# Slot layer of a decoder: alpha of two sequences in one tile, output product on two row halves, logits beside h in one PSUM bank

### What is the reference?

```python
NUM_SLOTS = 64
TOP_K = 8
def _forward(x, slot_init, slot_scale, w1, b1, w2, b2, gru_wih, gru_whh, gru_bih, gru_bhh, wv, bv, wo, bo, tau):
    S = jnp.broadcast_to((slot_init * slot_scale)[None], (Bn, Sn, D)).astype(x.dtype)
    slot_mean = S.mean(axis=1, keepdims=True)
    ctx = jnp.concatenate([x, jnp.broadcast_to(slot_mean, x.shape)], axis=-1)
    h = jax.nn.gelu(ctx @ w1.T + b1, approximate=False)
    route_logits = (h @ w2.T + b2) / (jnp.abs(tau) + 0.1)
    topk_vals, topk_idx = jax.lax.top_k(route_logits, TOP_K)
    topk_w = jax.nn.softmax(topk_vals, axis=-1)
    alpha = jnp.sum(topk_w[..., None] * jax.nn.one_hot(topk_idx, Sn, dtype=x.dtype), axis=-2)
    slot_input = jnp.einsum('bts,btd->bsd', alpha, x)
    slot_wsum = alpha.sum(axis=1) + 1e-08
    gi = (slot_input / slot_wsum[..., None]).reshape(Bn * Sn, D)
...
    S_new = h_new.reshape(Bn, Sn, D)     # h_new: a GRU step of the slots on gi
    slot_values = S_new @ wv.T + bv
    out = jnp.einsum('bts,bsd->btd', alpha, slot_values)
    return out @ wo.T + bo
```

### Which lines change?

Alpha of both sequences lies in one tile, sequence 0 in columns 0 to 63 and sequence 1 in columns 64 to 127, without zeros. It is turned by one transpose in place of two, and the copy takes 128 columns in place of 256. The turned alpha has the slots of sequence 0 on rows 0 to 63 and those of sequence 1 on rows 64 to 127; the output product is one matmul on each half of the rows, and the two write different PSUM banks. To have the banks, the logits go to the bank of the hidden product, which gets one wait more (for the logits of the pair before to be read out), and the slot inputs move to another bank. A semaphore increment on TensorE stands ahead of the output product, and the memset of alpha goes.

```diff
--- before.py
+++ after.py
@@ -104,7 +104,7 @@
             with ExitStack() as scope:
                 cross_attention(nc, scope, sem, a, score_banks, bank, x_sb, ident, ident_bf, cross, slot_weights)
             with ExitStack() as scope:
-                slots(nc, scope, sem, a, out, bank, x_sb, ident, cross, slot_weights)
+                slots(nc, scope, sem, a, out, score_banks, bank, x_sb, ident, cross, slot_weights)
 
 
 class SlotWeights:
@@ -1770,7 +1770,7 @@
             pairs(pool, step, TAIL, ahead=1)
 
 
-def slots(nc, scope, sem, a, out, bank, x_sb, ident, cross, w):
+def slots(nc, scope, sem, a, out, score_banks, bank, x_sb, ident, cross, w):
 
     def sb(name, shape, dt=F32):
         return scope.enter_context(nc.sbuf_tensor(name, shape, dt))
@@ -1799,9 +1799,8 @@
     chosen = sb("chosen", [128, 2, SLOTS])
     chosen_sum = sb("chosen_sum", [128, 2])
     chosen_inv = sb("chosen_inv", [128, 2])
-    alpha_all = sb("alpha", [128, 2, 2, PS])
-    alpha = [alpha_all[:, i, :, :] for i in range(2)]
-    alpha_t = [sb(f"alpha_t{i}", [128, 2, 128]) for i in range(4)]
+    alpha = [sb(f"alpha{i}", [128, PS]) for i in range(2)]
+    alpha_t = [sb(f"alpha_t{i}", [PS, 128]) for i in range(4)]
     w_sum = sb("w_sum", [128, 1])
     w_inv = sb("w_inv", [128, 1])
     gi = sb("gi", [128, D])
@@ -1820,8 +1819,9 @@
     y = [sb(f"y{i}", [128, 2, D]) for i in range(2)]
 
     set_up, dve_turn = sem("f_set_up"), sem("f_dve_turn")
-    tr_bank, hid_bank, logit_bank, in_bank, gate_bank, new_bank, out_bank = (
-        bank[0], bank[1], bank[2], bank[3], bank[4:6], bank[6], bank[7])
+    tr_bank, hid_bank, logit_bank, in_bank, gate_bank, new_bank = (
+        bank[0], bank[1][:, 0:PT], bank[1][:, PT:PT + 2 * SLOTS], bank[7], bank[4:6], bank[6])
+    alphaT_bank, out_banks = bank[2], score_banks[:, 2:4, 0:D]
 
     def s(name):
         return sem(f"f_{name}")
@@ -1865,7 +1865,7 @@
                 wait(pe, giT_ready, at.count(1, 0))
                 for tt in range(2):
                     half = slice(SLOTS * tt, SLOTS * tt + SLOTS)
-                    mm = pe.matmul(in_bank[half, 0:XW], alpha[at.par][:, tt, half], xn[at.off % BY][:, tt, :],
+                    mm = pe.matmul(in_bank[half, 0:XW], alpha[at.par][:, half], xn[at.off % BY][:, tt, :],
                                    start=True, stop=True, skip_group_check=True)
                 mm.then_inc(in_filled, 1)
 
@@ -1889,8 +1889,9 @@
             def hidden(at):
                 pe.wait_ge(xnT_ready, at.count(1, 1))
                 wait(pe, hid_ready, at.count(1, 0))
+                wait(pe, logit_ready, at.count(1, 0))
                 for c in range(C):
-                    mm = pe.matmul(hid_bank[:, 0:PT], w.w1[:, c, :], xn_t[:, c, :], start=(c == 0), stop=(c == C - 1))
+                    mm = pe.matmul(hid_bank, w.w1[:, c, :], xn_t[:, c, :], start=(c == 0), stop=(c == C - 1))
                 mm.then_inc(hid_filled, 1)
 
             def transpose_slots(at):
@@ -1909,9 +1910,7 @@
             def transpose_alpha(at):
 
                 wait(pe, y_ready, at.count(1, -2))
-                for tt in range(2):
-                    mm = pe.transpose(out_bank[:, 128 * tt:128 * tt + 128], alpha[at.par][:, tt, :], ident[:])
-                mm.then_inc(alphaT_filled, 1)
+                pe.transpose(alphaT_bank[:, 0:128], alpha[at.par][:], ident[:]).then_inc(alphaT_filled, 1)
 
             def transpose_inputs(at):
                 pe.wait_ge(in_step, at.count(3, 3))
@@ -1932,8 +1931,10 @@
                 pe.wait_ge(val_ready, at.count(1, 1))
                 later = 3 if at.back(-2).real else 2 if at.back(-1).real else 1
                 pe.wait_ge(alphaT_ready, at.count(1, later))
-                for tt in range(2):
-                    mm = pe.matmul(out_bank[:, D * tt:D * tt + D], alpha_t[at.off % BY][:, tt, :], slot_val[:],
+                pe.sem_inc(cross.pe_turn, 1)
+                for tt in range(2):
+                    half = slice(SLOTS * tt, SLOTS * tt + SLOTS)
+                    mm = pe.matmul(out_banks[:, tt, :], alpha_t[at.off % BY][half, :], slot_val[half, :],
                                    start=True, stop=True, skip_group_check=True)
                 mm.then_inc(out_filled, 1)
 
@@ -1962,13 +1963,12 @@
             def gelu(at):
                 act.wait_ge(hid_filled, at.count(1, 1))
                 wait(act, logit_filled, at.count(1, 0))
-                nc.scalar.activation(h_t[:], hid_bank[:, 0:PT], ACT.Gelu, bias=b1_all[:, 0:1]).then_inc(hid_ready, 1)
+                nc.scalar.activation(h_t[:], hid_bank, ACT.Gelu, bias=b1_all[:, 0:1]).then_inc(hid_ready, 1)
 
             def copy_alpha(at):
                 act.wait_ge(alphaT_filled, at.count(1, 1))
                 wait(act, out_filled, at.count(1, 1 - BY))
-                nc.scalar.activation(alpha_t[at.off % BY][:].rearrange("p t n -> p (t n)"), out_bank[:, 0:256],
-                                     ACT.Copy).then_inc(alphaT_ready, 1)
+                nc.scalar.activation(alpha_t[at.off % BY][:], alphaT_bank[:, 0:128], ACT.Copy).then_inc(alphaT_ready, 1)
 
             def copy_inputs(at):
                 act.wait_ge(giT_filled, at.count(1, 1))
@@ -2044,7 +2044,7 @@
             def route_logits(at):
                 dve.wait_ge(logit_filled, at.count(1, 1))
                 wait(dve, exp_ready, at.count(1, 0))
-                nc.vector.scalar_tensor_tensor(logits[:], logit_bank[:, 0:2 * SLOTS].rearrange("p (t n) -> p t n", t=2),
+                nc.vector.scalar_tensor_tensor(logits[:], logit_bank.rearrange("p (t n) -> p t n", t=2),
                                                inv_tau[:, 0:1], w.b2[:].unsqueeze(1).to_broadcast([128, 2, SLOTS]),
                                                ALU.mult, ALU.add).then_inc(logit_ready, 1)
 
@@ -2072,7 +2072,7 @@
                 dve.wait_ge(pick_step, at.count(4, 4))
                 wait(dve, alphaT_filled, at.count(1, -1))
                 for tt in range(2):
-                    nc.vector.tensor_scalar(alpha[at.par][:, tt, SLOTS * tt:SLOTS * tt + SLOTS], chosen[:, tt, :],
+                    nc.vector.tensor_scalar(alpha[at.par][:, SLOTS * tt:SLOTS * tt + SLOTS], chosen[:, tt, :],
                                             chosen_inv[:, tt:tt + 1], None, ALU.mult).then_inc(alpha_ready, 1)
 
             def gates(at):
@@ -2083,7 +2083,7 @@
             def output(at):
                 dve.wait_ge(out_filled, at.count(1, 1))
                 wait(dve, stored[at.par], at.turn(16, 0))
-                nc.vector.tensor_tensor(y[at.par][:], out_bank[:].rearrange("p (t d) -> p t d", t=2),
+                nc.vector.tensor_tensor(y[at.par][:], out_banks,
                                         x_sb[:, bass.ds(at.row, 2), :],
                                         ALU.add).then_inc(y_ready, 1)
 
@@ -2141,9 +2141,8 @@
                     output(given)
 
             norm_stats(At(0, 0))
-            nc.vector.memset(alpha_all[:], 0.0).then_inc(set_up, 1)
             nc.vector.memset(xn_all[:, :, :, D:XW], 1.0).then_inc(set_up, 1)
-            dve.wait_ge(set_up, 2)
+            dve.wait_ge(set_up, 1)
             dve.wait_ge(ln_step, 1)
             norm_moments()
             norm_scale(At(0, 0))
```

### Where does the old version spend its time?

The page is one execution under the profiler, slowest core; times in us unless marked ns, Lnnn a source line. Parts: engine busy times, 40 slices in busy tenths (PEclk is TensorE's granted clock), DMA queues, the critical chain, the costliest instruction groups (busy, mean ns, idle before and its releaser), DMA issues. The chain is left out here.

```text
span 1478.7 us, 57208 instructions
## 1 busy us (share of the span) xinstructions
PE 1407.6 (95%) x22238; PEld 1064.8 (72%) x22238; DVE 1088.6 (74%) x3025; ACT 900.5 (61%) x1573; POOL 823.5 (56%) x1152
## 2 busy tenths in 40 slices
PE   6999999999999999996999999999999949999997
PEld 4777777777777777774777777777777726766675
DVE  6777777777777777763477777777777748999996
ACT  2555555555555655553667676666667537778774
POOL 3455445554455544554377777877777753333442
PEclk9999999999999999997999999999999969999999
DMA  5500000000000000000300000000000000101111
GB/s 164 156 4 1 0 0 0 0 0 0 0 0 0 0 0 0 1 2 18 109 17 16 20 14 21 14 21 14 21 14 14 3 1 16 37 29 35 35 36 43
DMA packets 31207, 32.40 MB, mean 22 GB/s; under 512 B 3937, under 2 KB 29602, under 8 KB 31138
## 3 DMA queue, kind: packets, MB, share of 16 engines
q1 hardware_dynamic: 31138, 31.46, 6.9%
HBM read 23.06 MB, written 8.39 MB: 21 GB/s over the span
## 5 line engine op out<-in xcount | busy, mean ns | idle before, releaser
L1060 POOL TENSOR_SCALAR_AFFINE_SELECT a_probs_t<-a_probs_t 128x512 f32<-128x512 f32 x256 | 162.4, 669 | 62.2 <-ACT a_probs_t L709 62.2
L1595 DVE TENSOR_REDUCE c_neg_max<-score_banks 128x8 f32<-128x512 f32 (+1 forms) x128 | 116.6, 953 | 82.7 <-PE score_banks L1328 82.7
L1074 POOL TENSOR_TENSOR a_less<-a_attn,a_remote 128x512 f32<-128x512 f32 x32 | 40.8, 1274 | 218.1 <-DVE a_attn L884 218.1
L1736 POOL TENSOR_SCALAR_AFFINE_SELECT c_probs_t<-c_probs_t 128x512 f32<-128x512 f32 x256 | 153.8, 638 | 14.6 <-ACT c_probs_t L1522 13.8
L709 ACT ACTIVATE a_probs_t<-score_banks 128x2048 f32<-128x2048 f32 x64 | 120.2, 1878 | 47.0 <-PE score_banks L554 47.0
L1522 ACT ACTIVATE c_probs_t<-score_banks 128x2048 f32<-128x2048 f32 x64 | 120.3, 1879 | 26.2 <-PE score_banks L1356 26.2
L397 PE MATMUL side_banks<-a_xn_t,a_w_qk 128*128 128x256 f32 x512 | 134.7, 398 | 1.6 <-ACT a_xn_t L654 0.7
L861 DVE TENSOR_REDUCE a_neg_max<-score_banks 128x8 f32<-128x512 f32 (+1 forms) x128 | 116.4, 951 | 5.9 <-PE score_banks L524 5.9
L397 PEld LDWEIGHTS side_banks<-a_xn_t,a_w_qk 128*128 128x128 f32 x512 | 93.2, 197 | 13.0 <-issue 2.3
L2164 POOL TENSOR_TENSOR r_hn<-rz_t,half_hn 128x256 f32<-128x256 f32 x32 | 23.3, 729 | 138.5 <-ACT rz_t L1992 138.5
L664 ACT ACTIVATE a_k_z<-side_banks,a_b_k,row_half 128x256 f32<-128x256 f32 x128 | 61.8, 563 | 53.7 <-PE side_banks L397 53.7
(11 more groups left out here) (264 smaller groups left out, 3901.9 us busy)
## 6 DMA issues: line engine op xcount, KB each, us to landing
x_sb<-in_x SPq DMA_DIRECT2D x32, 256.0 KB, 3.0
ctx_in<-in_ctx SPq DMA_DIRECT2D x32, 256.0 KB, 2.7
out<-y SPq DMA_DIRECT2D x32, 256.0 KB, 2.1
w_ih<-in_ffn_w_ih SPq DMA_DIRECT2D x1, 768.0 KB, 4.8
w_hh<-in_ffn_w_hh SPq DMA_DIRECT2D x1, 768.0 KB, 6.0
a_raw_qk<-in_attn_qk_w SPq DMA_DIRECT2D x1, 512.0 KB, 3.8
a_raw_cross<-in_xattn_qk_w SPq DMA_DIRECT2D x1, 512.0 KB, 4.6
b_ih<-in_ffn_b_ih SPq DMA_DIRECT2D x1, 384.0 KB, 6.6
```

The lines of the kernel that those rows point to most:

```text
L1060: nc.gpsimd.affine_select(out=probs, in_=probs, pattern=[[0, 4], [1, 128]], compare_op=ALU.is_ge, fill=0.0, base=-1, channel_multiplier=-1 ...
L1595: ins = nc.vector.tensor_reduce(neg_max[:, tt, :].rearrange("p (i s l) -> p i s l", i=4, s=2)[:, :, :, late], all_scores[:, :, :, 128 * (1 ...
L1736: nc.gpsimd.affine_select(out=heads, in_=heads, pattern=[[0, 4], [1, 128]], compare_op=ALU.is_ge, fill=0.0, base=0, channel_multiplier=-1) ...
```

### How fast was the old version?

| | |
|---|---|
| time, median of 3 runs | 1481.04 us (1479.7 to 1481.35) |
| time of the profiled execution | 1480.41 us |
| its span | 1478.7 us |
| slot stage in the span | from about 1222 us to the end |
| busy in the whole span | PE 95%, DVE 74%, ACT 61%, POOL 56% |
| granted TensorE clock, 1230 to 1440 us | 1.00 of full |
| L1913 transposes of alpha, 1200 to 1440 us | 58, mean of one 278 ns |
| L1970 copy of the turned alpha (ACT, 128x256) | 29, mean 389 ns |
| L2086 output (DVE, 128x512 from PSUM) | 26, mean 684 ns |

### What did the forecast say?

VectorE and the loop through alpha were to bound the turn at about 7.63 us: 0.23 us over 30 turns is 7 us, plus about 1 us in the drain, 1481 - 8 = 1473 us; 8 in 10 between 1466 and 1479.

### Did it help?

New time over old: 0.997, so close to no change.

The changed kernel takes 1475.87 us (median of 8 runs, 1474.85 to 1477.69) against 1480.19 us (8 runs, 1479.12 to 1483.12) for the kernel before: a ratio of 0.997, 95% interval 0.996 to 0.9981, 4.3 us less. Its profiled execution took 1475.18 us, its span is 1473.5 us.

What follows compares the result with a forecast made beforehand.

Steps and rivals of the forecast that it cites:

- a turn shorter by 0.23 us: Slot stage, one pair of sequences: turn falls from 7.86 to about 7.63 us, 7 us over 30 full turns.
- the drain: End of the slot stage: about 1 us less, as the shorter output product lies on the last chain.
- the main cause: TensorE's output product: two row halves into two banks overlap, as the slot inputs' halves do, making the kernel faster.
- The product's saving: Output product on TensorE: from 0.95 us to the slot inputs' 0.59 us, 0.36 us less a pair.
- The saved transpose and copy counted as nothing: Alpha's transpose and part of ScalarE's copy: about 0.1 us of TensorE, counted as nothing; hidden product already waits for ScalarE.
- What takes part of it back: At the slot inputs: TensorE, 0.36 us earlier, waits for VectorE's alpha; VectorE and the loop through alpha bound the turn.
- the room: VectorE's slack, taken from its wait for GpSimd's r_hn_c: 5.8 us over some 25 pairs, 0.23 us each.
- The hidden product's new wait for the logits: Rival: the wait holds TensorE 0.2 us a turn longer than the product saves; 1486 us; chance of slower 0.05.
- The other rival: Output product: only the halves fail to overlap, time stays near 1481 us; chance of within 0.2% 0.10.

### Why the prediction came out right, and which of its terms were wrong

The prediction was 1473 us, 8 us less: 7 us from a turn shorter by 0.23 us, 30 times, and 1 us in the drain. The measured time is 1475.87 us, 4.3 us less, inside the forecast range of 1466 to 1479 us but little more than half of the forecast gain. The direction and the main cause were right; both terms of the sum were too large.

**The main cause, right.** The output product on two row halves into two banks is what made the kernel faster. With everything else of the change kept and only the product on all 128 rows again, the kernel took 1479.26 us, a ratio of 0.9997 (0.9988 to 1.0006) to the kernel before, and the turn was 7.74 us as before. With the product on halves the turn is 7.57 us. In the profiles the stage from its last preceding operation to the end takes 274.4 us in the kernel before, 274.8 us with the rest of the change alone, and 271.0 us with the whole change.

The Trainium skill, "TensorEngine Tiling (Array Packing)", Theoretical Speedup, gives up to 2 times for products on at most 64 rows; here it was 0.96 to 0.64 us, 1.5 times.

**The product's saving, somewhat too large.** The prediction expected 0.36 us less for the product, from the slot inputs, four instructions on two halves of the columns, which take 0.59 us. The product took 0.96 us before and takes 0.64 us where nothing else holds TensorE up, 0.32 us less. Ahead of it TensorE loses 0.09 us: the way from the first instruction of the GRU gates' product, the group ahead of it, to its own first instruction grew from 2.58 to 2.67 us. It does so without the semaphore increment as well (2.68), and not with the product on 128 rows (2.58), so it belongs to the change from 128 rows to 64. TensorE's turn fell by 0.32 - 0.09 = 0.23 us, from 7.74 to 7.51, which is just the turn of the changed kernel when one VectorE operation on the way to alpha, the reciprocal of the chosen weights' sum, is left out and alpha comes early.

The Trainium skill, same page, Key Properties, says that a change of tiling mode drains the engine. By that page a product of halves between products on all rows pays each time; the 0.09 us agree with it, and no run here tells a drain from another cost of the change.

**The saved transpose and copy counted as nothing, right.** One transpose in place of two and a copy of 282 in place of 389 ns left the turn at 7.74 us when they came without the product on halves. The reason given, that the hidden product behind them waits for ScalarE's copy of the turned x, agrees: that wait was 6.4 us in 25 turns in the kernel before and 8.3 us in 26 with the rest of the change alone, so most of what was saved ahead of it became waiting. In the changed kernel the transposes of the slot inputs wait for VectorE's gi as well (5.1 us in 25 turns, 0.3 us before).

**What takes part of it back, right in kind, wrong in its ground.** The prediction said that VectorE and the loop through alpha would hold TensorE up, and put the room at 0.23 us a turn. The number was VectorE's wait for GpSimd's r_hn_c, and that wait has no part in it; that it stood close to the true room, 0.18 us, was luck. With one of GpSimd's two operations ahead of that hand-over left out, an addition, the turn was 7.56 us after the change and 7.74 us before it, and VectorE's gap of 0.22 us stayed in place under another name: VectorE waits there for its own result. With a small operation more on VectorE ahead of slot_val (the slot values with their bias, which the output product reads), the turn was 7.56 us too, so VectorE's own stream does not set it either. The room is read from the time between alpha's end and the slot inputs' start: 0.23 us before, of which 0.05 us is the least, leaves 0.18 us. The loop is: slot inputs to the slot values' product on TensorE and ScalarE 3.34 us, from that to VectorE's slot_val 1.06, to alpha 2.69, alpha 0.42, back to the slot inputs 0.05, together 7.56 us. It is shown from both sides. The same VectorE operation put between slot_val and alpha raised the changed kernel's turn by all that it cost (0.06 us, to 7.62) and left the turn of the kernel before at 7.74. Taking 0.13 us out of that stretch, with the reciprocal left out, lowered the turn by only 0.05 to 0.06 us, because TensorE's order, 7.51 us, stands right behind. So before the change TensorE set the turn (7.74) and the loop stood behind (7.56); now the loop sets it and TensorE stands 0.05 us behind.

**The turns that cross a loop iteration, not counted.** The prediction took one such turn, 7.86 us, for the common one, which is 7.74 us. Every fourth turn crosses. Before, four turns took 3 x 7.74 + 7.86 = 31.08 us; now they take 7.57 + 7.56 + 7.65 + 7.83 = 30.61 us, which is 0.12 us a turn and not 0.17. Around a crossing of the changed kernel the slot inputs come 0.08 us later, the slot values' product another 0.08, slot_val 0.09 and alpha 0.09 us, 0.34 us over two turns. In the kernel before it is 0.12 us: there TensorE was later than alpha and covered VectorE's part. That these are the engines' own branches was not tested.

**The drain, wrong.** The prediction put 1 us there, for the shorter product on the last chain. From the last slot inputs to the end it is 19.0 us before and 19.2 us after. Only the very last output product lies on the last chain. Here it is in the kernel before, in the changed kernel, and with the rest of the change alone (the product on all 128 rows):

```profile
1474.22 1.13 PE L1936 MATMUL side_banks<-slot_val,alpha_t 128*128 128x256 f32 x4 [0.52 <-DVE slot_val L2042]
```

```profile
1468.89 1.23 PE L1937 MATMUL score_banks<-slot_val,alpha_t 64*128 64x256 f32 x4 [0.61 <-DVE slot_val L2042]
```

```profile
1472.15 2.07 PE L1936 MATMUL score_banks<-slot_val,alpha_t 128*128 128x256 f32 x4 [0.52 <-DVE slot_val L2041]
```

The busy time of each engine and the granted clock (third number from the end) around it, first before, then after:

```profile
1465.00:1470.00 5.00, 3.37 (x16) 2.42 (x15) 2.32 (x5) 1.32 (x3) 1.49 (x3) 1.00 0.15 54
1470.00:1475.00 5.00, 3.30 (x14) 2.05 (x14) 1.88 (x4) 0.38 (x1) 0.69 (x1) 1.00 0.15 52
```

```profile
1465.00:1470.00 5.00, 2.98 (x14) 1.42 (x10) 1.88 (x4) 0.38 (x1) 0.27 (x1) 0.87 0.15 52
1470.00:1475.00 5.00, 0.12 (x2) 0.00 (x0) 0.69 (x1) 0.00 (x0) 0.00 (x0) 0.50 0.15 52
```

In the changed kernel TensorE had been busy 2.98 of 5 us, and its clock fell from 2.4 GHz to the lower level, 1.2 GHz, about when the last product ran; in the kernel before it stayed at 2.4 GHz until that product was done. The product one pair earlier took 0.70 us at the full clock, 0.43 us less than before, and that saving was lost again with the clock. The fall does not need the halves: with the rest of the change alone the clock fell too (0.72 of full from 1470 to 1475 us), the last product took 2.07 us, and the drain 19.8 us. Against that run the halves saved 0.7 us in the drain; against the kernel before nothing arrived. Why the clock falls earlier with the rest of the change is open.

**The sum.** From the first slot inputs to the last it is 239.8 us before and 236.6 us after, 3.2 us. The start of the stage, from the last operation of the layer before to the first slot inputs, fell from 15.63 to 15.14 us, for the memset of alpha (0.48 us), a term that the prediction left out. That memset is the stage's first instruction, at 1206.73 us in the kernel before, well ahead of the 1222 us named for the stage in the table of the kernel before. With 0.2 us lost at the end this makes 3.4 us. The rest of the 5.2 us between the two spans, 1.8 us, lies ahead of the slot stage, in code that is the same. It need not be the change's: in a profile of the kernel before with only a small VectorE operation added to its slot stage, the last operation of the layer before started at 1202.72 us, against 1204.31 us in the kernel before and 1202.54 us in the changed kernel, a lead of 1.6 us without the change. 3.4 us is 0.23%, inside the interval of the measured ratio.

**The rivals, both wrong.** The hidden product's new wait for the logits was to cost up to 0.2 us a turn: with all the rest of the change but the halves the turn was 7.74 us, so it costs the turn nothing. The other rival, that the halves do not overlap, is answered by the product's 0.64 us in place of 0.96.

### What carries over to other kernels?

Where two engines feed each other, the room that a saving has is the time between the end of the one's result and the start of the other's work on it, less the least such time seen, read at the one hand-over where the loop closes. An idle time of the slower-looking engine elsewhere in its turn can be a wait for itself under another's name, and then it is no slack. Look for the next limit before counting a saving: here TensorE gave 0.23 us a turn and 0.17 us of it arrived, because a loop stood 0.18 us behind.

### What did the runs show of the hardware?

A VectorE operation of 0.15 us cost the changed kernel 0.06 us of its turn (7.56 to 7.62 us) when it stood between two independent operations, and nothing (7.56 us) in a gap that no row of the waits lists. Matmuls on 64 rows behind matmuls on 128 cost 0.09 us on the way in (2.58 to 2.67 us from the group ahead). Four instructions of 256 columns on two row halves took 0.64 us, and four of 257 columns on two column halves 0.59 us; why the row halves take longer stays open.
